# A transformer layer in fp32 on one core: 128-row products of the projections and the bf16 transposes issued as four products of 32 output rows

### What is the reference?

```python
# x: (4, 2048, 256) fp32, H = 16 heads of 16
q, k, v = heads(x @ Wq.T + bq), heads(x @ Wk.T + bk), heads(x @ Wv.T + bv)
att = softmax(causal(q @ k.T / sqrt(256)))
x = layernorm(x + (att @ v) @ Wo.T + bo)
# second step: x quantised to int8 by row (amax / 127), int8 weights
x_q = clip(round(x / x_scale), -128, 127)
y = (x_q @ weight_q.T) * x_scale * weight_scale + bias
out = layernorm(x + y)
```

### Which lines change?

A helper `product` cuts the output rows (the columns of the stationary operand) in steps of VW = 32 and issues one product or transpose for each; it gives back the last, on which the semaphore increment is put. L803, L808, L850, L867, L858 and L838 go through it. L833 and L883, which were already cut in this way, call the helper instead of a loop of their own. The fp32 transposes of x (L797) and of the weights stay whole. The plan, the order of the work and the waits are the same.

```diff
+            def product(out, left, right, transpose=False, **flags):
+                cols = left.shape[-1]
+                for lo in range(0, cols, VW):
+                    hi = min(lo + VW, cols)
+                    if transpose:
+                        last = nc.tensor.transpose(out[lo:hi], left[:, lo:hi], right)
+                    else:
+                        last = nc.tensor.matmul(out[lo:hi], left[:, lo:hi], right, **flags)
+                return last
...
-                    last = nc.tensor.matmul(ps, wT[:, x // CC, part, x % CC * P:(x % CC + 1) * P],
-                                            xT[:, a % 2, part, :], start=(part == 0), stop=(part == 1))
+                    last = product(ps, wT[:, x // CC, part, x % CC * P:(x % CC + 1) * P],
+                                   xT[:, a % 2, part, :], start=(part == 0), stop=(part == 1))
...
-                        last = nc.tensor.matmul(ps[:, part * C:(part + 1) * C], xT[:, a % 2, i, tile], wT[:, 2, i, :],
-                                                start=(i == 0), stop=(i == CC - 1))
+                        last = product(ps[:, part * C:(part + 1) * C], xT[:, a % 2, i, tile], wT[:, 2, i, :],
+                                       start=(i == 0), stop=(i == CC - 1))
...
-                    last = nc.tensor.transpose(ps.bitcast(BF16)[:PARTS * HG * TPC, 0:P],
-                                               max_split[:, x % 2].rearrange("p s m -> p (s m)"), ident16[:])
+                    last = product(ps.bitcast(BF16)[:, 0:P], max_split[:, x % 2].rearrange("p s m -> p (s m)"),
+                                   ident16[:], transpose=True)
...
-                        last = nc.tensor.matmul(ps[:, part * C:(part + 1) * C], yT[s][:, i, t * P:(t + 1) * P],
-                                                wT[:, 3, i, :], start=(i == 0), stop=(i == CC - 1))
+                        last = product(ps[:, part * C:(part + 1) * C], yT[s][:, i, t * P:(t + 1) * P],
+                                       wT[:, 3, i, :], start=(i == 0), stop=(i == CC - 1))
...
-                            last = nc.tensor.transpose(
-                                ps.bitcast(BF16)[:, (f * TPC + t) * P:(f * TPC + t + 1) * P],
-                                r_sb[s][:, t, f * P:(f + 1) * P], ident16[:])
+                            last = product(ps.bitcast(BF16)[:, (f * TPC + t) * P:(f * TPC + t + 1) * P],
+                                           r_sb[s][:, t, f * P:(f + 1) * P], ident16[:], transpose=True)
...
-                            last = nc.tensor.matmul(ps[:, t * C:(t + 1) * C],
-                                                    rT[s][:, f, (2 * x + t) * P:(2 * x + t + 1) * P], fT[:, f, :],
-                                                    start=(f == 0), stop=(f == CC - 1))
+                            last = product(ps[:, t * C:(t + 1) * C], rT[s][:, f, (2 * x + t) * P:(2 * x + t + 1) * P],
+                                           fT[:, f, :], start=(f == 0), stop=(f == CC - 1))
```

More of the change, by code:

```diff
@@ L830, in fill @@
                     cols = CH if kc < c else (i + 1) * P
[L831 to L834, removed]
+                    last = product(ps[:, 0:cols], q_stack[:KS, a % 2, c, h, i * P:(i + 1) * P],
+                                   k_stack[:KS, a % 2, kc, h, 0:cols], start=True, stop=True)
                 elif kind == "rows":
@@ L880, in scores @@
                     pe.wait_ge(exps_done, t - PS_RING + 1)
[L881 to L886, removed]
+                product(st_ps[t % PS_RING][:, 0:w], k_stack[:, g % 2, j // TPC, h, (j % TPC) * P:(j % TPC + 1) * P],
+                        q_stack[:, g % 2, c, h, off:CH], start=True, stop=True).then_inc(scores_ready, 1)
             def times_v(g, s):
```

### Where does the old version spend its time?

The page is one execution under the profiler, slowest core; times in us unless marked ns, Lnnn a source line. Parts: engine busy times, 40 slices in busy tenths (PEclk is TensorE's granted clock), DMA queues, the critical chain, the costliest instruction groups (busy, mean ns, idle before and its releaser), DMA issues. The chain is left out here.

```text
span 1948.3 us, 65974 instructions
## 1 busy us (share of the span) xinstructions
PE 1845.1 (95%) x26836; PEld 826.4 (42%) x26836; DVE 1609.1 (83%) x4124; ACT 1399.9 (72%) x2997; POOL 637.0 (33%) x1237
## 2 busy tenths in 40 slices
PE   7999999999899999999999999999989999999961
PEld 4434444444344444444434444444434444444421
DVE  4798888889888888888888888888979989999522
ACT  3447777777777777777777777777777877888771
POOL 5312213212434343331234352521232333321464
PEclk9989999999999999999999999999999999999985
DMA  7652414223243432414142341422323241410120
GB/s 235 175 130 63 119 54 105 76 89 96 67 106 103 87 129 68 143 46 121 46 97 93 111 126 54 97 95 87 97 64 96 68 95 47 107 41 29 45 89 27
DMA packets 168285, 176.31 MB, mean 90 GB/s; under 512 B 26992, under 2 KB 135024, under 8 KB 167984
## 3 DMA queue, kind: packets, MB, share of 16 engines
q1 hardware_dynamic: 166888, 171.42, 31.3%
q10 hardware_dynamic: 1096, 0.69, 0.1%
HBM read 103.61 MB, written 68.42 MB: 88 GB/s over the span
## 5 line engine op out<-in xcount | busy, mean ns | idle before, releaser
L946 ACT ACTIVATE probs<-banks 128x512 f32<-128x512 f32 (+3 forms) x2560 | 1197.3, 542 | 406.4 <-PE banks L883 399.2
L1017 DVE TENSOR_REDUCE max_part<-banks 128x1 f32<-128x512 f32 x1536 | 1001.8, 683 | 88.5 <-PE banks L833 81.7
L883 PE MATMUL banks<-q_stack,k_stack 99*32 99x512 bf16 (+3 forms) x10240 | 861.7, 350 | 9.1 <-ACT probs L946 6.7
L833 PE MATMUL banks<-k_stack,q_stack 96*32 96x512 bf16 (+3 forms) x10240 | 860.1, 352 | 9.3 <-DVE max_part L1017 4.2
L900 PE MATMUL banks<-probs,v_group 128*32 128x512 f32 (+3 forms) x5120 | 585.6, 532 | 20.2 <-POOL probs L690 19.8
L1020 DVE CUSTOM_DVE_ANT_0 masked_tile<-banks,causal 128x128 f32<-128x128 f32 (+3 forms) x1024 | 481.1, 482 | 56.0 <-PE banks L833 50.4
L883 PEld LDWEIGHTS banks<-q_stack,k_stack 99*32 99x32 bf16 x10240 | 272.8, 96 | 424.6 <-ACT probs L946 220.4
L833 PEld LDWEIGHTS banks<-k_stack,q_stack 96*32 96x32 bf16 x10240 | 276.5, 96 | 370.1 <-issue 167.4
L690 POOL TENSOR_SCALAR_AFFINE_SELECT probs<-probs 128x512 f32<-128x512 f32 x256 | 162.9, 638 | 758.2 <-ACT probs L946 726.9
L900 PEld LDWEIGHTS banks<-probs,v_group 128*32 128x32 f32 x5120 | 148.2, 110 | 105.2 <-POOL probs L690 27.0
L803 PE MATMUL banks<-xT,wT 128*128 128x512 f32 x256 | 142.4, 655 | 0.7 <-ACT xT L958 0.7
(11 more groups left out here) (92 smaller groups left out, 859.0 us busy)
## 6 DMA issues: line engine op xcount, KB each, us to landing
q_stack<-q_parts SPq DMA_DIRECT2D x384, 64.0 KB, 3.0
k_stack<-k_parts SPq DMA_DIRECT2D x384, 64.0 KB, 3.1
v_scratch<-v_pad SPq DMA_DIRECT2D x32, 512.0 KB, 4.0
v_group<-v_scratch SPq DMA_DIRECT2D x64, 256.0 KB, 5.0
y_scratch<-o_sb SPq DMA_DIRECT2D x64, 256.0 KB, 4.0
q_parts<-parts SPq DMA_DIRECT2D x32, 384.0 KB, 3.1
k_parts<-parts SPq DMA_DIRECT2D x32, 384.0 KB, 3.8
x_in<-in_L_attn_x SPq DMA_DIRECT2D x18, 512.0 KB, 5.1
```

The costliest lines, as they stand in the source:

```text
L833: last = nc.tensor.matmul(ps[r * VW:(r + 1) * VW, 0:cols], q_stack[:KS, a % 2, c, h, tile], k_stack[:KS, a % 2, kc, h, 0:cols], start=True ...
L883: last = nc.tensor.matmul(st_ps[t % PS_RING][r * VW:(r + 1) * VW, 0:w], k_stack[:, g % 2, j // TPC, h, tile], q_stack[:, g % 2, c, h, off: ...
L946: nc.scalar.activation(probs[:, s % PSLOTS, h, 0:w], st_ps[t % PS_RING][:, 0:w], ACT.Exp, scale=SCALE).then_inc(exps_done, 1)
L1017: last = nc.vector.reduce_max(slot, ps, AX_X)
```

### How fast was the old version?

| | |
|---|---|
| time, median of 3 | 1951.94 us (1945.37 to 1952.38) |
| the profiled execution: time, span | 1950.06 us, 1948.3 us |
| PE busy | 1845.1 us, 95% |
| DVE busy | 1609.1 us, 83% |
| ACT busy | 1399.9 us, 72% |
| POOL busy | 637.0 us, 33% |
| mean granted TensorE clock | 0.974 |
| L803, L808, L850 (fp32, 128x128 weights) | 142.4, 69.4, 62.4 us busy (and 11.2 us in 32 more records of L850) |

### Did it help?

The edit saved 3.0% of the run time.

The changed kernel took 1889.68 us (median; 1888.95 to 1891.40), against 1949.1 us for the kernel before, run beside it: a ratio of 0.9697, with a 95% interval of 0.9674 to 0.9720. The profiled execution has a span of 1887.9 us at a mean granted clock of 0.970 (before: 1948.3 us, 0.974).

A forecast was written before the change was run, and what follows sets the result against it. TensorE was taken to bound the kernel from about 100 to 1850 us. Savings of 60 us (fp32 groups) and 20 us (bf16) made 80; less a quarter, 62 us were left: 1952 - 62 = 1890 us, range 1866 to 1925.

The forecast's parts named there:

- The price of a group: Around each wider group between 32-row products: about 0.30 us lost beyond streaming for fp32, 0.2 us for bf16.
- The ceiling of 80 us: Most the change could save in the TensorE-bound stage: 60 us from 200 fp32 groups, 20 us from some 100 bf16 groups.
- from about 100 us TensorE bounds the kernel: TensorE sets the pace from about 100 to 1850 us; the stages before and after give nearly nothing.
- The quarter taken off: Off the 80 us: neighbouring groups share a switch, and TensorE waits more for banks as VectorE rises from 86% to 91% busy.
- the 62 us: Gain left for the whole kernel after the deduction from 80 us: 1952 - 62 = 1890 us.
- The way to the other side: Around the cut groups: loss belongs to fp32 projection weights, fourfold loads don't hide; 30 us more, 1982 us; chance of slower 0.04.

The follow-up runs named there:

- The bf16 groups alone: Changed kernel with the transposes of the maxima and of the rounded rows and the int8 step's products issued whole again: 1899.55 us, ratio 0.9749.

### Why was the prediction right, and where a step of it was off?

The prediction was 1890 us, within 1866 to 1925; the changed kernel took 1889.7 us, against 1949.1 us beside it.

**The main cause.** Whenever TensorE passed from products of 32 output rows to wider ones, and back, the weights of the next group were not loaded under the streaming of the one before. The kernel before did this 268 times in its middle, there and back, for the projections, the output projection, the int8 step and the bf16 transposes. An output projection between attention groups started 0.32 us behind a 512-column score group that occupies the array for 0.22, and took 1.06 us for 0.86 us of streaming. Cut into 32-row products it starts after 0.22 and takes 0.86. Taking for each group in TensorE's timeline the distance to the next group's start, less the time of its columns at 2.4 GHz, these groups lost 80.1 us between 201 and 1741 us, and 11.4 after the change.

The Trainium skill, TensorEngine Tiling (Array Packing), Key Properties, states a rule that bears on this: changing the tiling mode, not just the tile, drains the engine. The traces agree, with 0.11 us lost ahead of most wider groups. They show a second loss, inside the group: 0.20 us in an fp32 group and 0.11 in a bf16 one. It is about as long as one weight load (0.19 and 0.10 us), so it is read as the load that isn't hidden; that reading is argued and not isolated.

**That it is the switch, and not wide or fp32 products as such,** was shown in three ways. With v and the output projection whole again the kernel took 1914.9 us; with only half of the products in each such group whole, and the same number of switches, 1921.1 us, where half the price would have been 1904. With the fp32 groups in two products of 64 rows it took 1932.6 us: this cut, too, is another than the neighbours', and it pays 0.28 us a group. And with every eighth score product, bf16 and with the same streaming, issued whole, it took 1929.8 us: 40 us slower with fewer instructions.

**The price of a group: right.** The prediction had 0.30 us for an fp32 group (0.10 on the way in and 0.20 in it). The means before were 0.12 and 0.20, and 0.02 to 0.05 of the sum stays. It had 0.2 for a bf16 group; the int8 step lost 0.21 and the rounded rows 0.24. The transposes of the maxima lost 0.29, but 0.10 of it stayed after the change: part of it is a wait for the split of the maximum on GpSimd, and was no switch.

**The ceiling of 80 us: right in size, but the gain begins later, and a few us are lost first.** The prediction let TensorE bound the kernel from about 100 us on. The changed kernel is 1.6 us ahead at 69 us and some 2 us behind from 97 to 140 us, although 10 of the changed groups lie in between. Only from there does the lead grow, to 0.8 us at 217 us, by about 0.04 us a us as in the middle. So the step "from about 100 us TensorE bounds the kernel" was early by some 40 us. In that stretch VectorE is busy 10.00 of 10 us in parts. At about 115 us, in a window in which TensorE is busy 8.4 us of 10 before and 8.7 after, the granted clock falls, and from 120 to 130 us its mean is 0.55 and 0.50, where 0.50 is the lower of its two levels. Between 70 and 140 us the lower level lasts 24 us in the changed kernel and 14 in the kernel before. Ten us more at half the rate are, by an estimate, up to 5 us of streaming, and 4 us were lost. The kernel with every eighth score product whole had the lower level for 14 us there, and it needed 146.9 us for the work from the first product of probabilities and v to its 320th record, which took the changed kernel 148.6, in spite of its added switches. That speaks for the clock; no run isolates it. With VectorE's maxima taken over half of the columns the kernel's first 216 us became 12 us shorter and the clock stayed at full level from 110 to 130 us. How much of the 12 us is the clock's and how much VectorE's own was not separated.

**The quarter taken off: right in size, for partly wrong reasons.** The prediction took off a quarter of 80 us for groups that stand side by side and for waits, and went on with 62 us, where the sum gives 60: 1892 and not 1890 us. By the same measure 11.4 us stay around the changed groups (5.6 of them at the maxima) and 10.8 us more appear between attention groups, 28% of the 80.1 in all. Groups side by side have almost no part in it: there are 6 such pairs in the middle, and every other changed group has attention on both sides. VectorE rose to 89% busy, not 91%. It is one source of the waits, as predicted: relieved, the middle became 7.7 us shorter. But it is the smaller part of what the change added. Of the gaps of over 0.15 us between attention groups, those ahead of the scores for the maxima, which wait for VectorE, grew by 1 us, those ahead of the other scores by 2, and those ahead of probabilities times v by 7 (22.6 to 29.8 us). These hang on ScalarE and GpSimd, which masks the probabilities: TensorE's waits for masked probabilities rose from 16.2 to 20.4 us, and they didn't go when VectorE was relieved. That the forecast came within 1 us of the measured time is luck: the mechanism and the prices were right, but the onset, the quarter's reasons and the 62 us were off by a few us each and offset one another.

**What comes back differs from change to change.** The whole change lost 11 of 69 us to waits. The bf16 groups alone are worth 17.4 us on TensorE and only 10 us at the end, give or take 6, and 64 us of switches added to the score products cost 40 us. Beside TensorE, busy 98% of the time, stand VectorE at 89% and ScalarE at 78%; each microsecond put in or taken out on TensorE is partly a wait moved.

**The way to the other side** was that the loss belonged to the fp32 weights of the projections, and that fourfold instructions, each with its load, wouldn't hide: 1982 us. It didn't come. Sixteen fp32 records of 32 rows follow each other at full rate; the load time of the whole kernel rose from 826 to 862 us, and no kind of group loses by it. And the bf16 groups pay for the switch as well.

### What carries over to other kernels?

Look in TensorE's timeline at the starts and not at the busy share, which was 98% of the middle with and without the loss: where a group with another output width than its neighbours starts late and ends late, give it the neighbours' cut, even if that takes four instructions for one. It pays where such groups are single among others and TensorE sets the pace; in the first 140 us here, where VectorE was full in parts and the clock low in others, the same edit gave nothing. Of an amount read from TensorE's timeline, take off what the waits for engines that are busy 80 to 90% will give back: here 16% of the whole change, and nearly half of its small bf16 part.

### What did the runs show that was not expected?

- A half-wide cut is no compromise: products of 64 rows between 32-row groups cost 0.28 us a group on the mean, products of 128 rows 0.32.
- The loss inside the group doesn't grow with its products. One fp32 product of 512 columns, two of 256, and one of 256 behind a cut one all lost 0.20 us.
- The loss can be seen in the load records: the first load of a 128-row group starts with its own matmul, where 32-row loads start 0.22 us ahead of theirs. The gap ahead of a load is no sign by itself: the 128-row loads stand behind one of 0.43 us with no semaphore to explain it, but gaps of 0.3 us stand ahead of hidden 32-row loads too.
- The loss inside a group goes with the length of one load: 0.20 us for one of 0.19 (fp32, 128 rows), 0.16 for 0.14 (fp32, 64 rows) and 0.11 for 0.10 (bf16).
- In the front of the kernel the profiled clock was lower after the change (0.83 and 0.86 from 90 to 100 and from 130 to 140 us, where it was 1.00 before), beside the change's missing gain there.
